# Down products of the sixteen routed and two shared experts as three products of fp32r words

**Trace summary.** One profiled execution on the slowest core, in us unless ns is written; L12 is line 12 of the kernel. 1 busy time (PEld: TensorE's weight loads), 2 busy tenths in 40 slices (PEclk: granted clock), 3 DMA queues, 4 the chain that ended last, 5 costly groups with the idle time before them and its releaser, 6 DMA issues.

```text
span 218.4 us, 5123 instructions; the slowest of 8 cores (216.5 to 218.4 us)
## 1 busy us (share of the span) xinstructions
PE 209.3 (96%) x2121; PEld 177.2 (81%) x2121; DVE 135.2 (62%) x326; ACT 120.0 (55%) x277; POOL 21.0 (10%) x25
## 2 busy tenths in 40 slices
PE   6799999999999999999889999989999999999994
PEld 5696887878998698776679888866798988898884
DVE  2439999677850459676655346644656876577551
ACT  3114999556416450042317367647399976697650
POOL 6003033804500000000200000000000000000000
PEclk9999999999999999999999888888888888888888
DMA  5999999975060664559999973000509999100000
GB/s 99 310 329 336 291 330 344 318 224 211 20 269 3 235 214 159 182 203 321 306 311 332 375 252 156 3 2 0 177 29 293 297 335 350 71 0 3 0 3 21
DMA packets 7302, 42.09 MB, mean 193 GB/s; under 512 B 936, under 2 KB 1536, under 8 KB 2928
## 3 DMA queue, kind: packets, MB, share of 16 engines
q1 hardware_dynamic: 6992, 41.30, 56.8%
q10 hardware_dynamic: 288, 0.48, 1.0%
HBM read 41.66 MB, written 0.11 MB: 191 GB/s over the span
## 4 chain that ended last, share of the span: by engine, by line
PE 88%; DVE 5%; DMA 3%; issue 1%; ACT 0%; SPq 0%; DVEq 0%
PE bank L197 60%; PE bank L1281 7%; PE bank L1282 3%; DMA ring<-w_qk 3%; PE bank L199 3%; PE bank L200 3%; PE bank L201 3%; PE bank L1200 3%; PE bank L928 2%; PE bank L1285 1%; PE bank L886 1%; DVE X L702 1%; PE bank L988 1%; DVE stats L520 1%; PE bank L1286 0%
## 5 line engine op out<-in xcount | busy, mean ns | idle before, releaser
L197 PE MATMUL bank<-xT,ring 128*64 128x112 f32 x1008 | 58.0, 280 | 1.5 <-DMA ring<-w_qk 1.2
L197 PEld LDWEIGHTS bank<-xT,ring 128*64 128x64 f32 x1008 | 55.0, 150 | 4.9 <-issue 2.8
L1281 PE MATMUL bank<-split,qz 128*112 128x512 f32 x56 | 23.0, 446 | 0.0
L502 ACT ACTIVATE hT<-bank,cb_sb 128x112 f32<-128x112 f32 x64 | 17.2, 350 | 0.6 <-PE bank L197 0.5
L835 DVE TENSOR_TENSOR hl<-hT,qz 128x448 fp32r<-128x448 f32 x16 | 10.0, 625 | 11.6 <-ACT qz L508 11.6
L197 PE MATMUL bank<-ring,hT 128*64 128x256 f32 (+2 forms) x120 | 17.0, 389 | 0.1
L1282 PE MATMUL bank<-split,hl 128*112 128x256 f32 x56 | 16.9, 302 | 0.0
L928 PE MATMUL bank<-ident 128*128 128x128 f32 x84 | 13.6, 318 | 1.6 <-POOL ident L243 1.6
L928 PEld LDWEIGHTS bank<-ident 128*128 128x128 f32 x84 | 12.4, 228 | 2.8 <-POOL ident L243 1.6
L1281 PEld LDWEIGHTS bank<-split,qz 128*112 128x112 f32 x56 | 11.3, 201 | 4.0 <-DVE split L828 0.7
L793 DVE CUSTOM_DVE_ANT_0 p<-bank,mask_sb 112x375 f32<-112x375 f32 x16 | 8.7, 547 | 8.7 <-PE bank L197 8.5
(11 more groups left out here) (239 smaller groups left out, 386.2 us busy)
## 6 DMA issues: line engine op xcount, KB each, us to landing
ring<-w_e SPq DMA_DIRECT2D x10, 1024.0 KB, 8.7
late<-w_e SPq DMA_DIRECT2D x6, 1024.0 KB, 12.8
ring<-w_gu SPq DMA_DIRECT2D x4, 1024.0 KB, 7.3
ring<-w_f SPq DMA_DIRECT2D x3, 1024.0 KB, 6.7
ring<-w_wq SPq DMA_DIRECT2D x2, 1024.0 KB, 12.0
ring<-w_w SPq DMA_DIRECT2D x2, 1024.0 KB, 17.6
ring<-w_dn SPq DMA_DIRECT2D x4, 512.0 KB, 6.6
ring<-w_qk SPq DMA_DIRECT2D x2, 512.0 KB, 7.9
```

The source lines that it names most:

```text
L197: return nc.tensor.matmul(o, left, right, start=start, stop=stop)
L502: ins = A(hT[:, e % 2, f, :], ps[2 + 2 * (e % 2) + f // 4][:, (f % 4) * T:(f % 4 + 1) * T], ACT.Gelu, bias=cb[:, b:b + 1])
L1281: nc.tensor.matmul(at[0:T, :].rearrange("p (w d) -> p w d", w=2), hh[:, e % 2, f, :], both, start=f == 0, stop=False)
```

**Starting point.**

- median time (lowest to highest of 3 executions): 220.52 us (220.16 to 220.62)
- time of the profiled execution: 220.29 us
- its span, slowest core (all cores): 218.4 us (216.5 to 218.4)
- busy share of the span: TensorE, VectorE, ScalarE, GpSimd: 96%, 62%, 55%, 10%
- chain that ended last, by engine: TensorE 88%, VectorE 5%, DMA 3%
- granted clock of TensorE, 69 to 113 us; 120 to 150 us: 1.00; 0.81
- expert stage of the first layer: about 76.3 to 99.7 us
- ScalarE copy to high words, 128 x 1024; 128 x 448: 1.05 us; 0.58 us
- GpSimd subtraction to low words, 128 x 1024 (mean of 4): 2.51 us

**Computes.**

```python
def _L0_ffn_ref(hidden_states, gate_kernel, gate_bias, w_gate, w_up, w_down, sw_gate, sw_up, sw_down):
    ...
    g = jnp.einsum('nh,ehm->enm', x, w_gate)
    u = jnp.einsum('nh,ehm->enm', x, w_up)
    inter = jax.nn.silu(g) * u
    y_e = jnp.einsum('enm,emh->enh', inter, w_down)
    y = jnp.einsum('ne,enh->nh', combine, y_e)
    shared = jnp.dot(jax.nn.silu(jnp.dot(x, sw_gate)) * jnp.dot(x, sw_up), sw_down)
    return (y + shared).reshape(orig_shape)
```

**Change tried.** The down weights of all eighteen experts are split into high words (a copy to fp32r on ScalarE) and low words (the float32 weight minus the high word, on GpSimd), in the two `split` buffers, a group at a time. The activations of each group are split in the same way, high words on ScalarE into `hh`, low words on GpSimd into `hl`. Each expert's down product, two float32 products on halves of the tokens, becomes three fp32r products on all 112 tokens. A down chunk's ring slot is given back when its low words are made. The multiplication of the second group's activations stands before the last steps of the ranking in VectorE's order. The semaphores of the weights' words are merged into `w_hi` and `w_lo`.

```diff
-    **{f"dn{g}": ("c_y", (PAIRS_BEFORE + [9])[g + 1]) for g in range(len(GROUPS))},
+    **{f"dn{g}": ("w_lo", g + 5) for g in range(len(GROUPS))},
...
+        def c_words(g):
+
+            n, at = GROUPS[g][1], g % 4 % 2 * 2 * INNER
+            return split[g % 4 // 2][:, at:at + n * 2 * D].rearrange("p (e w d) -> p e w d", w=2, d=D)
...
+                def c_w_lo(g):
+                    pool.wait_ge(s("w_hi"), g + 5)
+                    both = c_words(g)
+                    nc.gpsimd.tensor_tensor(both[:, :, 1, :], w(f"dn{g}", 0, GROUPS[g][1] * D).rearrange("p (e d) -> p e d", d=D), both[:, :, 0, :].bitcast(F32),
+                                            ALU.subtract).then_inc(s("w_lo"), 1)
+
+                c_w_lo(0)
+                c_w_lo(1)
+                for g, (_, n) in enumerate(GROUPS):
+                    pool.wait_ge(s("c_h_hi"), g + 1)
+                    nc.gpsimd.tensor_tensor(hl[:, g % 2, 0:n, :], hT[:, g % 2, 0:n, :], hh[:, g % 2, 0:n, :].bitcast(F32), ALU.subtract).then_inc(s("c_h_lo"), 1)
+                    if 1 <= g < len(GROUPS) - 1:
+                        c_w_lo(g + 1)
...
                 ln_second_half(LN_M, LN_BANKS[LN_M][1], LN2)
+                def c_w_hi(g):
+                    act.wait_ge(*loaded(f"dn{g}"))
+                    if g == 0:
+                        act.wait_ge(s("x_q"), 2)
+                    elif g == 2:
+                        act.wait_ge(s("x_y"), 1)
+                    elif g == 4:
+                        act.wait_ge(s("c_y"), PAIRS_BEFORE[1])
+                    A(c_words(g)[:, :, 0, :], w(f"dn{g}", 0, GROUPS[g][1] * D).rearrange("p (e d) -> p e d", d=D), ACT.Copy).then_inc(s("w_hi"), 1)
+
+                c_w_hi(0)
                 for f in range(FT):
                     if f % 4 == 0:
                         act.wait_ge(s("m_h"), f // 4 + 1)
...
+                c_w_hi(1)
                 ln_sqrt(LN_C)
...
                     A(gate[:, g % 2, 0:n, :], ps[2 + 2 * (g % 2)][:, 0:n * T].rearrange("p (e i) -> p e i", i=T), ACT.Silu).then_inc(s("c_gate"), 1)
+                    act.wait_ge(s("c_hid"), g + 1)
+                    A(hh[:, g % 2, 0:n, :], hT[:, g % 2, 0:n, :], ACT.Copy).then_inc(s("c_h_hi"), 1)
+                    if 1 <= g < len(GROUPS) - 1:
+                        c_w_hi(g + 1)
...
                 rank(score[:, :], E0, keep[:, :])
+                c_hidden(1)
                 c.link(V.tensor_scalar(keep[:, :], keep[:, :], 4.0, None, ALU.is_lt))
...
-                c_hidden(1)
                 for g in range(2, len(GROUPS)):
...
                 def c_down(g):
-                    use(f"dn{g}")
-                    pe.wait_ge(s("c_hid"), g + 1)
+                    pe.wait_ge(s("w_lo"), g + 5)
+                    pe.wait_ge(s("c_h_lo"), g + 1)
...
-                        ins = on_halves(bank, col, hT[:, g % 2, e, :], w(f"dn{g}", e * D, D), not summed or e == 0, not summed or e == 1)
+                        ins = mm(ps[bank][0:T, col:col + D], (hh[:, g % 2, e, :], hl[:, g % 2, e, :]), (c_words(g)[:, e, 0, :], c_words(g)[:, e, 1, :]),
+                                 not summed or e == 0, not summed or e == 1)
```

More of the change, by code:

```diff
@@ L48 @@
     "qk0": ("a_qk", 2), "qk1": ("a_qk", 2), "qk2": ("a_qk", 4), "v": ("a_v", 2), "ao": ("a_y", 1),
-    "wq": ("x_wq_lo", 2), "xwo": ("x_xwo_lo", 2), "w1": ("m_h", 2), "w2": ("m_y", 1), "qv1": ("d_v", 1), "wq1": ("e_q", 2),
+    "wq": ("w_lo", 2), "xwo": ("w_lo", 4), "w1": ("m_h", 2), "w2": ("m_y", 1), "qv1": ("d_v", 1), "wq1": ("e_q", 2),
     "f0": ("e_h", 2), "f1": ("e_h", 4), "f2": ("e_w2", 1), "wo1": ("e_y", 1),
     **{f"gu{g}": ("c_h", g + 1) for g in range(len(GROUPS))},
-    **{f"dn{g}": ("c_y", (PAIRS_BEFORE + [9])[g + 1]) for g in range(len(GROUPS))},
+    **{f"dn{g}": ("w_lo", g + 5) for g in range(len(GROUPS))},
     **{f"e1_{e}": ("f_h", 2 * e + 2) for e in range(E1)},
@@ L58 @@
 SPLIT = ["wk", "wv"]
+X_WORDS = {"wq": 0, "xwo": 2}
 SLOT, SLOTS, LATE, LANES = 1024, 13, 6, 12
@@ L259, in x_w_lo @@
                     for half in range(2):
-                        pool.wait_ge(s(f"x_{name}_hi"), half + 1)
+                        pool.wait_ge(s("w_hi"), X_WORDS[name] + half + 1)
                         hi, lo = x_pair(name, half * INNER, INNER)
-                        nc.gpsimd.tensor_tensor(lo, w(name, half * INNER, INNER), hi.bitcast(F32), ALU.subtract).then_inc(s(f"x_{name}_lo"), 1)
+                        nc.gpsimd.tensor_tensor(lo, w(name, half * INNER, INNER), hi.bitcast(F32), ALU.subtract).then_inc(s("w_lo"), 1)
                 x_w_lo("wq")
@@ L352, in x_w_hi @@
                     act.wait_ge(s("ctx_ready"), {"wq": 6, "xwo": 12}[name])
-                    A(x_pair(name, half * INNER, INNER)[0], w(name, half * INNER, INNER), ACT.Copy).then_inc(s(f"x_{name}_hi"), 1)
+                    A(x_pair(name, half * INNER, INNER)[0], w(name, half * INNER, INNER), ACT.Copy).then_inc(s("w_hi"), 1)
                 x_w_hi("wq", 0)
@@ L1024, in _ @@
                             pe.wait_ge(s("x_xT_lo"), k + 1)
-                            pe.wait_ge(s("x_wq_lo"), k + 1)
+                            pe.wait_ge(s("w_lo"), k + 1)
                         ins = mm(ps[1 + n][0:T, :], cut(xTw, slice(None), k), x_pair("wq", k * INNER + 512 * n, 512), k == 0, k == KT - 1)
@@ L1049, in _ @@
                     pe.wait_ge(s("x_o_hi"), n + 1)
-                    pe.wait_ge(s("x_xwo_lo"), n + 1)
+                    pe.wait_ge(s("w_lo"), n + 3)
                     for f in range(4 * n, 4 * n + 4):
```

**Outcome.** The kernel now needs 0.81% more time.

The changed kernel takes 222.35 us (median of 10 runs), the kernel before 220.56 us (10 runs beside it). The ratio is 1.0081, 95% interval 1.0063 to 1.0099: slower by 1.8 us, where 0.3 us faster was forecast.

A forecast was written before the change was run, and what follows sets the result against it. TensorE's products were taken to bound the expert stage until the last group, where VectorE's sums set its end. 220.52 - 0.4 + 0.2 = 220.3 us, and a little freed TensorE time makes 220.2 us, range 219.3 to 221.2.

The forecast's parts named there:

- Those sums start no earlier: Expert stage, second group: its second pair of down products waits for VectorE's sums as before, and those start no earlier.
- Three fp32r products save 0.07 us an expert: TensorE's down products: 0.43 us an expert becomes 0.36 us, freeing 1.3 us for all eighteen, most of it not kept.
- the 0.4 us earlier start of the last group's sums: End of the expert stage: last activations and VectorE's chain of four sums, 2.15 us, start 0.4 us earlier: minus 0.4 us.
- The low words of the last group's activations come ahead of VectorE's need: Last group of the expert stage: the last low words, near 97.6 us, are ahead of VectorE's need.
- GpSimd needs about 1.0 us for 448 columns: Each group's low words in the expert stage: a GpSimd subtraction of 448 columns takes about 1.0 us.
- ScalarE's copy of down weights, put ahead of Gelu in the MLP, costs 0.2 us: Before Gelu: ScalarE idled 0.81 us, gets 1.05 us more work; Gelu and the products behind it come 0.2 us later.
- The clock's fall stays where it is: Late in the kernel: the clock's fall near 119 us was left where it is.
- The way to slower that was held strongest: Expert stage: GpSimd subtractions half as long again, down products wait some 0.3 us a group, 221.3 us; slower overall 0.25.
- 0.3 us a group were expected: Expert stage's down products on TensorE: 0.07 us freed an expert, 0.3 us a group of four.

**Why the prediction was wrong.**

The main cause of the 1.8 us: two small VectorE steps of the experts' ranking were held by GpSimd's new subtractions of activations and took 0.89 us instead of 0.17 us and 0.94 us instead of 0.23 us, together 1.43 us on the chain that leads to the weighted sums. With the comparison's output and the scaling's input kept in PSUM and nothing else changed the kernel took 221.23 us instead of 222.35 us (1.0016 of the kernel before instead of 1.0081), and one such subtraction put into the kernel before, with nothing waiting for it, took it from 220.58 to 222.00 us. The Trainium skill, page "SBUF — State Buffer", section "Who interferes with whom", says that VectorE and GpSimd share a pair of ports and that the later of two contending instructions waits for the whole of the earlier one; that an operation of a tensor with a scalar, as the comparison and the scaling are, can take both ports under conditions on its operands; that a VectorE instruction with two SBUF inputs contends with a GpSimd one that reads SBUF; and that reductions never do. The traces agree in each: 0.89 us for the comparison and 0.17 us with its output in PSUM, 1.13 us for a step with two SBUF inputs, 0.17 us for a reduction.

Point by point:

- "Those sums start no earlier" for the second group: they started 1.44 us later (14.42 us behind the norm instead of 12.98 us). This is the step that failed. The prediction took VectorE's rows over unchanged while it put GpSimd to work beside them. Even the second group's first pair of down products, which had started 0.32 us behind the work ahead of it, then stood 1.48 us behind it, because the sums had not yet freed its bank.
- Three fp32r products save 0.07 us an expert: they save nothing. The up and down products of four experts took 4.82 us instead of 4.79 us. The prediction took 1.73 us for the float32 block from starts of matmuls; from the starts of weight loads it is 94.17 - 92.56 = 1.61 us, and 94.45 to 96.06 us, again 1.61 us, with the new products. Inside the new block the products do start 0.117 us apart, twelve of them 1.40 us, and the other 0.2 us go at its ends: 0.21 us from the first product's start to the second's, and 0.20 us from the last one's to the next block's, where 0.117 us lie between two products inside. That the change between the two kinds of product is the reason is likely, and not shown. So there was no freed time to keep, and the 0.4 us earlier start of the last group's sums was never to be had.
- The low words of the last group's activations come ahead of VectorE's need for the products made from them: this held, narrowly. The last group's subtraction ended at 99.88 us, its products began at 100.03 us after a wait of 0.61 us, and the last sum began at 101.05 us, 0.14 us behind the sum before it, where it was 0.15 us before.
- GpSimd needs about 1.0 us for 448 columns: 1.13 to 1.15 us. Its 0.1 us too much did little harm, if any: from the start of the first weighted sum to that of the last the stage took 12.96 us instead of 12.88 us.
- ScalarE's copy of down weights, put ahead of Gelu in the MLP, costs 0.2 us: it cost 0.02 us (9.79 us instead of 9.77 us from norm to norm). Gelu began 0.15 us later, but TensorE was still at the products ahead of it.
- The clock's fall stays where it is: behind the second cross attention's norm the full clock lasted 10.2 to 11.2 us instead of 7.4 to 10.4 us, which gave back 0.4 us up to the last norm.
- The way to slower that was held strongest was GpSimd slowed by VectorE, at 221.3 us. It was the other way round: GpSimd kept its 1.14 us, and VectorE waited.
- Not thought of at all: 0.38 us between the last sum and the next statistics. The moved multiplication makes VectorE's program one instruction longer, and a pause at a fixed place in its stream, which was hidden before, falls in front of the statistics. The multiplication moved alone brought the pause (0.94 us instead of 0.57 us), and one more satisfied wait in the changed kernel took it away (0.57 us). The Trainium skill, page "Runtime: NRT & Kernel Launch", section "Instruction fetch mechanics", says that an engine's code is refilled in blocks of 256 instructions and that the crossing is mostly hidden. A pause at a fixed place agrees with it; that it is a block's edge isn't shown, since the records of VectorE number only some of what it fetches.

The account: + 0.02 (Gelu) + 1.43 (the two holds) + 0.38 (the pause) + 0.09 (the rest of the stage) - 0.43 (clock) = 1.49 us in the profiled executions from the norm before the MLP on. The ways to that norm differ by 0.2 us on the mean of the cores, 62.96 us before and 63.14 us after, which is within what the cores differ among themselves (62.1 to 63.9 us). That makes 1.7 us, as the mean spans do, and lies within the interval of the ratio (1.4 to 2.2 us).

**What to carry to other kernels.**

Before work is given to an idle GpSimd, look at what VectorE does at the same time: a tiny step on its critical chain that scales or compares in SBUF, or reads two operands there, can be held until the GpSimd instruction that it starts beside is nearly over, and a PSUM operand takes such a step out of the way. Price a block of products from one block's start to the next one's, its two ends included, and not from a single product's spacing; here 0.3 us a group were expected and none was there. And a saving that has to go through another engine's sums is none until those sums move.

**What the runs showed of the hardware.**

- A hold is counted as busy time of the held instruction: 1.13 us for 112 x 16 numbers, with no wait in any view. The hold ends a little ahead of the end of GpSimd's record: taking the length that each step has when it isn't held, the comparison's own work began at 83.04 - 0.17 = 82.87 us, 0.14 us ahead of 83.01 us, the scaling's 0.20 us ahead, and that of the step with two SBUF inputs in the kernel with the PSUM operands at 83.39 - 0.42 = 82.97 us, 0.15 us ahead of 83.12 us.
- A pause of 0.36 to 0.38 us in four kernels, the same on all cores, on VectorE. It shows in front of the statistics when they are the 188th instruction in VectorE's records, and not when they are the 187th or 189th; there, by the account above, it falls beside a step of 0.42 or 0.43 us that hides it.
- Some cores kept the full clock to the end in two of the profiled executions: in the kernel with the PSUM operands two cores had a granted clock of 1.000 and spans of 206.4 and 204.8 us, the other six 0.908 to 0.917 and 217.1 to 219.3 us. The granted 0.81 of the second half is worth some 12 us, far more than anything in this study. What decides it stays open.
